# Product keys: the eight heads' weights summed on TensorE instead of GpSimd and VectorE

**Profiler page.** One profiled execution on the slowest core, in us unless ns is written; L12 is line 12 of the kernel. 1 busy time (PEld: TensorE's weight loads), 2 busy tenths in 40 slices (PEclk: granted clock), 3 DMA queues, 4 the chain that ended last, 5 costly groups with the idle time before them and its releaser, 6 DMA issues. The chain is left out here.

```text
span 2335.5 us, 32273 instructions
## 1 busy us (share of the span) xinstructions
PE 1903.4 (81%) x9854; PEld 967.5 (41%) x9854; DVE 1502.9 (64%) x4039; ACT 924.6 (40%) x1172; POOL 499.3 (21%) x387
## 2 busy tenths in 40 slices
PE   4989997666534772899988999699999999999990
PEld 4535554334322440233332333233333326777770
DVE  7468875998995984878775777478777742011002
ACT  4023433323211331166654666366666673212220
POOL 4000001667664555200000000000000041000005
PEclk7999999877765995599998999799999999999995
DMA  4200000000002449201313050403131002112305
GB/s 136 91 1 0 0 0 1 1 1 1 0 0 89 126 133 182 63 1 17 50 18 49 1 65 2 65 2 43 24 43 23 1 1 114 59 67 108 116 12 155
DMA packets 60382, 108.48 MB, mean 46 GB/s; under 512 B 12240, under 2 KB 43216, under 8 KB 57424
## 3 DMA queue, kind: packets, MB, share of 16 engines
q1 hardware_dynamic: 51664, 92.93, 17.0%
q0 software_dynamic: 8576, 13.78, 2.1%
HBM read 70.62 MB, written 35.91 MB: 46 GB/s over the span
## 5 line engine op out<-in xcount | busy, mean ns | idle before, releaser
L1784 DVE TENSOR_REDUCE at_peak<-at_pM 128x1 f32<-128x512 f32 (+3 forms) x1120 | 712.7, 673 | 248.7 <-PE at_pM L1631 143.4
L1734 ACT ACTIVATE at_prob<-at_pS 128x1024 f32<-128x1024 f32 (+3 forms) x640 | 549.9, 897 | 352.7 <-PE at_pS L1657 180.7
L1631 PE MATMUL at_pM<-op_k,op_q 96*128 96x512 bf16 (+3 forms) x1280 | 433.2, 369 | 60.5 <-ACT at_masksb L1723 32.1
L1657 PE MATMUL at_pS<-op_q,op_k 97*128 97x512 bf16 (+3 forms) x1280 | 359.8, 351 | 35.6 <-issue 33.9
L1631 PEld LDWEIGHTS at_pM<-op_k,op_q 96*128 96x128 bf16 x1280 | 118.3, 98 | 445.9 <-DVE at_peak L1784 373.6
L1671 PE MATMUL at_pO<-at_prob,op_v 128*17 128x512 f32 (+3 forms) x2560 | 299.4, 540 | 0.0
L1596 POOL DMA_DIRECT2D op_q<-at_mrow x128 | 61.3, 486 | 900.9 <-ACT at_mrow L1742 895.4
L883 POOL TENSOR_TENSOR pk_prod<-pk_a,pk_ex 128x2048 f32<-128x2048 f32 x32 | 117.9, 3685 | 429.5 <-DVE pk_a L975 429.5
L1657 PEld LDWEIGHTS at_pS<-op_q,op_k 97*128 97x128 bf16 x1280 | 116.2, 99 | 139.7 <-issue 41.1
L1987 PE MATMUL me_pH<-me_xT,ex_w 128*128 128x320 f32 x512 | 140.9, 436 | 0.6 <-DVE me_xT L2035 0.6
L1997 PE MATMUL me_pO<-ex_w,me_h 128*128 128x256 f32 x640 | 139.6, 379 | 0.6 <-ACT me_h L2018 0.6
(11 more groups left out here) (233 smaller groups left out, 2575.9 us busy)
## 6 DMA issues: line engine op xcount, KB each, us to landing
ex_w<-in_w SPq DMA_DIRECT2D x16, 1024.0 KB, 10.0
split_rows<-pj_parts SPq DMA_DIRECT2D x32, 384.0 KB, 3.3
op_q<-split_rows SPq DMA_DIRECT2D x48, 256.0 KB, 9.2
op_k<-split_rows SPq DMA_DIRECT2D x48, 256.0 KB, 19.4
moe_in<-ss_zeros SPq DMA_DIRECT2D x20, 256.0 KB, 3.1
ex_xe<-moe_in SPq DMA_DIRECT2D x8, 640.0 KB, 4.5
moe_out<-me_eo POOLq DMA_DIRECT2D x8, 640.0 KB, 10.3
v_padded<-pj_vp SPq DMA_DIRECT2D x32, 136.0 KB, 2.9
```

Source lines behind the costliest of these rows:

```text
L1631: last = nc.tensor.matmul(bank, q[0:MROW, s, h, i * P:(i + 1) * P], k[0:MROW, s, h, ch * BLK:ch * BLK + width], start=True, stop=ch < qt)
L1657: last = nc.tensor.matmul(pS[:, pair, x, r * P:], k[0:ROWS, s, h, kt * P:(kt + 1) * P], q[0:ROWS, s, h, qt * BLK + r * P:(qt + 1) * BLK], ...
L1734: nc.scalar.activation(prob[:, step % RING, pair * 2:pair * 2 + 2, r * P:], pS[:, pair, :, r * P:], ACT.Exp, scale=HD ** -0.5).then_inc(p_ ...
L1784: nc.vector.tensor_reduce(peak[:, heads[0]:heads[0] + n, qs, ch], pM[:, bank_of(it, u), 0:n * width].rearrange("p (h k) -> p h k", h=n), A ...
```

**Old kernel.**

- time, median of 3 runs: 2342.05 us
- span of the profiled execution: 2335.5 us
- product-key pairs in the trace: first gate product (L1005) at 424.1 us, sixteenth at 730.3 us
- PE, DVE, ACT, POOL busy in 420 to 730 us: 163.8, 279.5, 72.3, 219.5 us
- POOL L883, L887, L890, mean of one: 3685, 2408, 1268 ns
- DVE L998 (128x2), shortest, median, longest: 161, 3482, 3483 ns
- PE idle before L792, waiting for L998: 139.1 us over 16
- PE L792, L800, mean of one record: 434, 603 ns

**Task.**

```python
# product keys on xn = layernorm(x), 4096 tokens, 8 heads
q = (xn @ Wq + bq).reshape(B, S, 8, 64); q = batchnorm(q)
s0, s1 = l2norm(q[..., :32]) @ l2norm(key0).T, l2norm(q[..., 32:]) @ l2norm(key1).T
ts0, ti0 = top_k(s0, 4); ts1, ti1 = top_k(s1, 4)
w = softmax(all 16 sums ts0[i] + ts1[j])           # per head
idx = ti0[i] * 32 + ti1[j]                         # clipped to the 256 experts
out = sum over heads and k of  w * gelu(expert_down[idx] . xn) * expert_up[idx]
x = x + ssm(xn) + out
# then layer 1: causal attention (16 heads) + mixture of 8 experts
```

**Modification.** TensorE makes the sum over heads: for each tile and each half of the experts, eight products with the identity accumulate in PSUM, which turns and sums `prod` at once. GpSimd only multiplies, and adds the clipped weight to head 0 of `prod`. VectorE adds no heads; it computes the clipped weight before `a0` and hands it over in two slots.

```diff
-        last_w = sb("last_w", [P, 2, 1])
+        last_w = sb("last_w", [P, 2, 2, 1])
...
-                    pe.wait_ge(wt_ok, n + 1)
                     pe.wait_ge(gw_ok, n + 1)
                     for t in range(2):
+                        pe.wait_ge(prod_ok, n * 2 + t + 1)
                         for e in range(DC):
-                            last = nc.tensor.transpose(turned[:, e, t * P:(t + 1) * P], wt[:, t, e * P:(e + 1) * P], ident[:])
-                    last.then_inc(turn_ok, 1)
+                            for x in range(PK_HEADS):
+                                last = nc.tensor.matmul(turned[:, e, t * P:(t + 1) * P], prod[:, t, x, e * P:(e + 1) * P], ident[:],
+                                                        start=x == 0, stop=x == PK_HEADS - 1)
+                        last.then_inc(summed, 1)
...
                             nc.gpsimd.tensor_tensor(prod[:, t].rearrange("p h (a b) -> p h a b", a=ROWS_IN),
                                                     first.broadcast_to(shape), second.broadcast_to(shape), ALU.mult).then_inc(multiplied, 1)
-                            pool.wait_ge(multiplied, (k * 2 + t) * 2 + 1)
-                            nc.gpsimd.tensor_tensor(prod[:, t, 0:PK_HEADS // 2], prod[:, t, 0:PK_HEADS // 2],
-                                                    prod[:, t, PK_HEADS // 2:], ALU.add).then_inc(multiplied, 1)
-                            pool.wait_ge(multiplied, (k * 2 + t) * 2 + 2)
-                            nc.gpsimd.tensor_tensor(prod[:, t, 0:PK_HEADS // 4], prod[:, t, 0:PK_HEADS // 4],
-                                                    prod[:, t, PK_HEADS // 4:PK_HEADS // 2], ALU.add).then_inc(prod_ok, 1)
+                            pool.wait_ge(last_ok, k + 1)
+                            pool.wait_ge(multiplied, k * 2 + t + 1)
+                            clipped = prod[:, t, 0, PK_EXP - 1:]
+                            nc.gpsimd.tensor_tensor(clipped, clipped, last_w[:, slot, t], ALU.add).then_inc(prod_ok, 1)
...
+                        self.st.inc(nc.vector.tensor_tensor(far[:], far[:], share[:], ALU.mult))
+                        self.so_far()
+                        self.st.inc(nc.vector.tensor_tensor(far[:], far[:], z3[:, :, :, 1], ALU.mult))
+                        self.so_far()
+                        nc.vector.tensor_reduce(last_w[:, self.slot, :, 0], far[:], AX_X, ALU.add).then_inc(last_ok, 1)
                         (a0 as before)
-                def add_heads(n, t):
-                    dve.wait_ge(prod_ok, n * 2 + t + 1)
-                    nc.vector.tensor_tensor(wt[:, t, :], prod[:, t, 0, :], prod[:, t, 1, :], ALU.add).then_inc(summed, 1)
-                def add_last(n):
-                    dve.wait_ge(summed, n * 2 + 4)
-                    dve.wait_ge(last_ok, n + 1)
-                    nc.vector.tensor_tensor(wt[:, :, PK_EXP - 1:], wt[:, :, PK_EXP - 1:], last_w[:], ALU.add).then_inc(wt_ok, 1)
                 def leave(n, b, h, p):
-                    dve.wait_ge(turn_ok, n + 2)
+                    dve.wait_ge(summed, n * 2 + 4)
```

More of the change, by code:

```diff
@@ L706, in product_keys @@
         a0 = sb("a0", [P, 2, 2, PK_HEADS, ROWS_IN])
-        last_w = sb("last_w", [P, 2, 1])
+        last_w = sb("last_w", [P, 2, 2, 1])
         prod = sb("prod", [P, 2, PK_HEADS, PK_EXP])
-        wt = sb("wt", [P, 2, PK_EXP])
         g = sb("g", [P, 2, DC, BLK])
@@ L719, in product_keys @@
         names = ("relay", "piece", "piece_out", "sq_ok", "n2_ok", "root_ok", "norm_turned", "inv_ok", "sc_ok", "s_ok", "ex_ok", "search",
-                 "a0_ok", "multiplied", "prod_ok", "summed", "wt_ok", "turn_ok", "gw_ok", "o_ok", "o_left")
+                 "a0_ok", "multiplied", "prod_ok", "summed", "last_ok", "gw_ok", "o_ok", "o_left")
         (relay, piece, piece_out, sq_ok, n2_ok, root_ok, norm_turned, inv_ok, sc_ok, s_ok, ex_ok, search,
-         a0_ok, multiplied, prod_ok, summed, wt_ok, turn_ok, gw_ok, o_ok, o_left) = (sem("pk_" + n) for n in names)
+         a0_ok, multiplied, prod_ok, summed, last_ok, gw_ok, o_ok, o_left) = (sem("pk_" + n) for n in names)
         def rounds(engine, step, first=0):
@@ L884, in _ @@
                                                     first.broadcast_to(shape), second.broadcast_to(shape), ALU.mult).then_inc(multiplied, 1)
-                            pool.wait_ge(multiplied, (k * 2 + t) * 2 + 1)
-                            nc.gpsimd.tensor_tensor(prod[:, t, 0:PK_HEADS // 2], prod[:, t, 0:PK_HEADS // 2],
-                                                    prod[:, t, PK_HEADS // 2:], ALU.add).then_inc(multiplied, 1)
-                            pool.wait_ge(multiplied, (k * 2 + t) * 2 + 2)
-                            nc.gpsimd.tensor_tensor(prod[:, t, 0:PK_HEADS // 4], prod[:, t, 0:PK_HEADS // 4],
-                                                    prod[:, t, PK_HEADS // 4:PK_HEADS // 2], ALU.add).then_inc(prod_ok, 1)
+                            pool.wait_ge(last_ok, k + 1)
+                            pool.wait_ge(multiplied, k * 2 + t + 1)
+                            clipped = prod[:, t, 0, PK_EXP - 1:]
+                            nc.gpsimd.tensor_tensor(clipped, clipped, last_w[:, slot, t], ALU.add).then_inc(prod_ok, 1)
             @block.vector
             def _(dve):
-                dve.nop().then_inc(turn_ok, 1)
                 dve.nop().then_inc(o_ok, 1)
@@ L976, in shares, with leave @@
                                                 ALU.mult).then_inc(a0_ok, 1)
[L977 to L984, removed]
-                        assert self.st.n == PER_K
-                last_ok = sem("pk_last_ok")
-                def add_heads(n, t):
-                    dve.wait_ge(prod_ok, n * 2 + t + 1)
-                    if t == 0:
-                        dve.wait_ge(turn_ok, n + 1)
-                    nc.vector.tensor_tensor(wt[:, t, :], prod[:, t, 0, :], prod[:, t, 1, :], ALU.add).then_inc(summed, 1)
-                def add_last(n):
+                        assert self.st.n == PER_K
+                def leave(n, b, h, p):
                     dve.wait_ge(summed, n * 2 + 4)
-                    dve.wait_ge(last_ok, n + 1)
-                    nc.vector.tensor_tensor(wt[:, :, PK_EXP - 1:], wt[:, :, PK_EXP - 1:], last_w[:], ALU.add).then_inc(wt_ok, 1)
-                def leave(n, b, h, p):
-                    dve.wait_ge(turn_ok, n + 2)
                     dve.wait_ge(piece_out, b * PIECES + PIECES + 2)
@@ L1024, in step @@
                         pair.only_four()
-                    add_heads(n, 0)
-                    if after:
                         pair.mark()
@@ L1030, in step @@
                         pair.shares()
[L1031 to L1034, removed]
                     leave(n, b + i // 2, i // 2, i % 2)
@@ L1043, in _ @@
                 scale(1, 0, 0, 1)
-                for stage in (pair.only_four, pair.mark, pair.mask, pair.sums, pair.shares, pair.rest):
+                for stage in (pair.only_four, pair.mark, pair.mask, pair.sums, pair.shares):
                     stage()
```

**Effect.** The kernel now needs 2.5% less time.

The kernel with the change took 2281.98 us (median of four, 2276.65 to 2283.38) against 2339.99 us before in the same comparison: ratio 0.9749, 95% interval 0.9734 to 0.9763, so 58 us faster. The profiled executions have spans of 2280.2 and 2335.5 us.

The account below looks back on a forecast made before the run. VectorE was taken to bound the product-key stage before, TensorE most pairs after. Savings of 20 us over 11 pairs and 16 us in the last four, together 36 us, gave 2306 us, range 2285 to 2328.

Parts of the forecast that it names:

- VectorE sets the pace before: Product-key stage of the kernel before: VectorE limits it, 20.4 us per pair of tiles, busy for 279.5 of 310 us.
- the stall: VectorE's two-element add of the clipped weight takes 3.3 us per pair, ending with GpSimd's multiply; the change removes it.
- TensorE becomes the limit, at full clock: Changed product-key stage: TensorE limits at about 18.6 us per pair, granted clock about 1.00 instead of 0.72.
- the strongest way to slower: Clock stays near 0.8, sum takes some 10 us, kernel about 2372 us; slower by over 0.3% had chance 0.08.
- The sum: TensorE's sum over heads in the product-key stage: 32 float32 products, 64 records, 7.8 us per pair.
- 1.8 us less over 11 pairs (20 us): Product-key stage, pairs limited by TensorE: each falls to about 18.6 us, saving 20 us in all.
- A long pair: Even pair on TensorE, with query pieces, from one gate product to the next: 20 us.
- a short one: Odd pair on TensorE, with outputs, down pieces and norms, from one gate product to the next: 16.7 us.
- handovers: Handovers between engines, included in the forecast of about 18.6 us per pair where TensorE is the limit.
- the wait for the gates' eviction: TensorE's wait in an even pair, counted at 2.4 us, with 0.7 us for the gate product counted separately.
- pieces and scores: TensorE's work in an even pair: query pieces 7.0 us and score products 1.95 us.
- the last four: Last four pairs of the stage, without pieces: they fall to VectorE's 16 us, saving about 4 us each, 16 us.

**Why the prediction was right in direction and too small.**

**The main cause.** The change makes the kernel 58 us faster (2339.99 to 2281.98 us) because VectorE, the limit of the product-key stage, no longer works and waits in additions whose inputs are two tensors in SBUF (the on-chip memory that the engines share) while GpSimd runs. Those additions held VectorE for 52.4 + 19.9 = 72.3 us, most of it a 3.3 us wait of a two-element add for GpSimd's multiply, in every pair but the last. In the changed kernel they are gone. From the first gate product to the sixteenth VectorE was busy for 276.4 us before and 212.3 after, 64.1 us less, and idle for 29.8 and 41.2 us, 11.4 more, mainly as it now waits for TensorE's longer sum. That makes the 52.7 us by which the stage became shorter. A two-element add of two SBUF tensors put back beside the multiply in the changed kernel, with six small maxima ahead of it, took it from 2282 to 2310.2 us; the maxima account for at most 9.1 of these 28 us.

**Right: VectorE sets the pace before, and the stall is the largest item.** The old kernel with VectorE's head additions and the work for the clipped weight ahead of the operation that starts GpSimd's multiply, the clipped weight's add split into two adds with one SBUF tensor each, and nothing moved to another engine, took 2301.0 us: 37.5 of the 58 us.

**Right: TensorE becomes the limit, at full clock.** With half of the head sum left out the changed kernel took 2255.1 us, 27 us less, and VectorE waited 11.3 us for TensorE ahead of the gate products instead of 37.0. In the loop of the first twelve pairs the granted clock went from 0.78 to 1.00, with TensorE busy for 205.9 of 220 us. A clock that stays near 0.8 with pairs of 22 to 23 us, named as the strongest way to slower, did not come. The sum was forecast at 7.8 us and took 7.3 us for 64 records without a gap.

**Wrong: "1.8 us less over 11 pairs (20 us)".** This is the step that failed: the saving in the loop, where TensorE becomes the limit. Its eleven intervals from gate product to gate product became 39.4 us shorter. The term was mis-sized at both ends.

- The pair before. 20.4 us came from first to last gate product, divided by 15. That mean holds the last interval, which has no search of a next pair and took 11.8 us. The eleven intervals of the loop average 232.6 / 11 = 21.15 us, two of them being 23.2 and 24.5 us, the latter with 2.4 us in which VectorE waited for nothing that the profile shows. Error: 0.75 x 11 = 8.2 us.
- The pair after. 18.6 us was forecast; 193.3 / 11 = 17.57 us was measured. A long pair took 19.08 us (20 forecast), a short one 16.33 (16.7 forecast), and the 0.25 us that was put on top for handovers was already inside the terms, since those were taken from starts and ends in a timeline; in the long pair the wait for the gates' eviction with the gate product was put at 3.1 us and took 2.8, of which TensorE spent 2.00 on output products; pieces and scores 8.75 instead of 8.95, and the sum up to the next gate product 7.5 instead of 7.8. Error: 1.03 x 11 = 11.3 us.

Together 19.5 us, the whole difference between 20 and 39.4.

**Nearly right: the last four.** 16 us forecast, 13.3 measured. Three intervals lost 15.5 us, as VectorE needed 15.4 us per pair there and not the 16 forecast, and took 20.6 before; but the last grew from 11.8 to 14.0 us: there the old add took 0.16 us and left nothing to save, and the sum's 64 records took 9.57 us after a time of less work on TensorE (granted clock 0.80 in the last 35 us).

**Why the range missed.** From 2342 us, 36 us of gain was the likeliest case and 57 us the most that the range allowed. With the right base of 21.15 us the same terms give 21.15 - 18.6 = 2.55 us per pair, 28 + 16 = 44 us, a forecast of 2298, and a range of the same width, down to 2277, would have held 2282. About 2.6 us lie outside the fifteen intervals; 1.5 of them are the output products after the last gate product, 3.45 us before and 1.99 after at the higher clock.

**What the prediction left unsaid.** It called the stall a property of one add, and taking that add away seemed worth its 3.3 us. It is not. With the add in a form with one SBUF tensor, and nothing else changed in the old kernel, it took 0.33 us for both halves, and the next two-tensor operation, 128x16 elements, took 3.24 us instead of 0.16; the kernel took 2333.7 us, 6 us less. With the add moved to GpSimd and the clipped weight computed earlier for it, and both head additions where they were, tile 0's head addition took up to 3.83 us, against 0.91 in the mean before, and the kernel took 2342.4 us, no gain. The change does well because it leaves VectorE no such operation in GpSimd's time, and shortens that time from (3.69 + 2.41 + 1.27) x 2 = 14.7 us of GpSimd per pair to (3.64 + 0.19) x 2 = 7.7.

What stays open: how much of the changed kernel's gain over the old one with VectorE's order changed (2282 against 2301 us) is work taken from VectorE, and how much GpSimd's shorter turn; no run separates them. An estimate from rows: in the three intervals where VectorE is the limit of both, the reordered kernel takes 18.4 us per pair and the changed one 15.4. The two head additions (0.76 us), the two clipped adds (0.33), the wait for TensorE's transposes (1.21) and the mask's wait for GpSimd (0.6) make 2.9 of these 3.0 us, so GpSimd's shorter turn would be about a fifth there.

**What to carry to other kernels.**

When a tiny VectorE operation lasts as long as a GpSimd instruction and ends with it, don't price its removal at its duration: look for the next operation with two SBUF tensors and ask where GpSimd will be when it comes. Clear VectorE's whole stretch beside GpSimd of such operations, by order first (here 37.5 us for a few moved lines and one add in another form), by another engine second. Operations with one SBUF tensor are not all free of it; look at their durations beside GpSimd too. For the base of a per-step estimate take the intervals one by one and leave out the last.

**What was not expected of the hardware.**

- In this stage the wait goes with operands, not with size or shared data: an add of 128x2 elements from tensors that nobody else touches took 3.33 us beside a multiply on GpSimd, while maxima with one SBUF input ran on beside it at 0.11 us each, and gate products with one input in PSUM (TensorE's output memory) took 0.69 us as ever. The search's match-and-replace operations, whose rows name two SBUF tensors (`pk_top`, `pk_s`), took 0.17 us each beside GpSimd as well as alone, in the kernel before; an instruction of its own loads the eight values of `pk_top`.
- One SBUF tensor is no guarantee. After the stage, in the changed kernel's projections, four VectorE operations that scale rows of `res` by numbers per partition took 1.38 us alone, and 3.18 us where one of them (2.21 us) met an addition on GpSimd and ended 0.15 us after it:

```profile
697.96 1.38 DVE L1246 TENSOR_SCALAR pj_xn<-res,pj_mv,pj_rstd 128x256 f32 x4 [0.20 <-DVE pj_rstd L1240]
...
711.96 3.18 DVE L1246 TENSOR_SCALAR pj_xn<-res,pj_mv,pj_rstd 128x256 f32 x4
712.20 2.15 POOL L1120 TENSOR_TENSOR pj_rest<-pj_r,pj_parts 128x1024 f32<-128x1024 f32 x1 [2.25 <-ACT pj_parts L1148]
```

- It works both ways, instruction by instruction: in the old kernel with VectorE's order changed, VectorE's mask (2.10 us, 1.22 in the kernel before) waited for a GpSimd fold that ended at 545.93, and the next fold, begun at 546.01, took 2.13 instead of 1.27 us, until 1.1 us after the mask's end. "SBUF — State Buffer" of the Trainium skill, section "SBUF: two separate sides", calls this an exclusive lock that whichever comes first holds for its whole instruction; these rows agree.
- TensorE took 32 float32 products against the identity, where 4 transposes had stood, and the stage still became shorter: 64 records of 128 columns took 7.3 us at a granted clock of 1.00 and 9.6 us in the last pair.
